# State-space layer and low-rank MLP on eight cores: order of mask, x-group and second-norm work in the first tile

## The edit

Four things are changed, all in the first tile. The masks of head pair q + 1 are made before the gates of pair q, partly between the evictions of the output group, and ScalarE's exponentials move in step. An x group runs with the contraction step k outside and the four row blocks inside, in PSUM banks 0 to 3 in place of 2 and 3; each of its weight places is then read in one stretch and given back on its own (`pe_xw`). The second tile's norm (its broadcast on TensorE, scales and copies) comes one x group later, and its row statistics are split between two output groups. GpSimd issues the broadcast for pair 3 before it loads more rows, ten weight parts earlier.

```diff
@@ -143,7 +143,7 @@
         sem(n) for n in ("pe_lnb", "pe_dt", "pe_bc", "pe_z", "pe_atm", "pe_btm", "pe_g"))
     pe_t, pe_p, pe_h, pe_q, pe_f, pe_xs, pe_y, pe_hinc, pe_o = (
         sem(n) for n in ("pe_t", "pe_p", "pe_h", "pe_q", "pe_f", "pe_xs", "pe_y", "pe_hinc", "pe_o"))
-    pe_zp, pe_xp, pe_op = (sem(n) for n in ("pe_zp", "pe_xp", "pe_op"))
+    pe_zp, pe_xp, pe_op, pe_xw = (sem(n) for n in ("pe_zp", "pe_xp", "pe_op", "pe_xw"))
 
     v_u = sem("v_u")
     v_pro, v_st, v_dg, v_na, v_bc, v_a, v_stk, v_gb = (
@@ -200,8 +200,9 @@
     stream = []
     for q in range(4):
         stream += [((dw, WZ + 4 * q + 2 * kh + fh), pe_z, 4 * q + 2 * fh + 2) for fh in range(2) for kh in range(2)]
-        stream += [((dw, WX + 8 * (q // 2) + 4 * h + 2 * kh + q % 2), pe_xs, 4 * q + 4)
-               for kh in range(2) for h in range(2)]
+        for i in range(4):
+            place = (dw, WX + 8 * (q // 2) + 4 * (i % 2) + 2 * (i // 2) + q % 2)
+            stream += [(place, pe_xw, 3 * q + i + 1) if i < 3 else (place, pe_xs, 4 * q + 4)]
         if q:
             stream += [((dw, WO + 4 * (q - 1) + i), pe_o, 4 * q) for i in range(4)]
     stream += [((dw, WO + 12 + i), pe_o, 16) for i in range(4)]
@@ -278,7 +279,7 @@
         def ln_broadcast(j):
             e.wait_ge(v_dg, j + 1)
             if j == 1:
-                e.wait_ge(v_h, 3)
+                e.wait_ge(v_h, 5)
             elif j:
                 e.wait_ge(v_f, 4 * (j - 1))
             e.matmul(ps(6), ones[:, 0:128], Wf[:, 0:512], start=True, stop=True)
@@ -308,8 +309,10 @@
                 n = 4 * q + i
                 if i % 2 == 0:
                     w = [slot(), slot()]
-                if i >= 2 or q == 1:
+                if i >= 2:
                     e.wait_ge(s_z, n - 1)
+                elif q == 1:
+                    e.wait_ge(v_xs, i + 1)
                 elif q >= 2:
                     e.wait_ge(v_o, 4 * (q - 2) + 3)
                 for k in range(8):
@@ -481,17 +484,23 @@
                 mm.then_inc(pe_f, 1)
 
         def x_group(q):
-            w = [slot(), slot(), slot(), slot()]
-            for c in range(NC):
-                n = 4 * q + c
-                if c >= 2 or q == 1:
-                    e.wait_ge(v_xs, n - 1)
-                elif q >= 2:
-                    e.wait_ge(v_o, 4 * (q - 2) + 4)
-                for k in range(8):
-                    mm = e.matmul(ps(2 + c % 2), uT[0][:, k, c * 128:(c + 1) * 128],
-                                  w[k // 2][:, (k % 2) * 512:(k % 2 + 1) * 512], start=(k == 0), stop=(k == 7))
-                mm.then_inc(pe_xs, 1)
+
+            for k in range(8):
+                if k % 2 == 0:
+                    w = slot()
+                for c in range(NC):
+                    if k == 0 and c < 2:
+                        e.wait_ge(s_z, 4 * q + 3 + c)
+                    elif k == 0 and c == 2 and q == 1:
+                        e.wait_ge(v_xs, 4)
+                    elif k == 0 and c == 2 and q >= 2:
+                        e.wait_ge(v_o, 4 * (q - 2) + 4)
+                    mm = e.matmul(ps(c), uT[0][:, k, c * 128:(c + 1) * 128], w[:, k % 2 * 512:(k % 2 + 1) * 512],
+                                  start=(k == 0), stop=(k == 7))
+                    if k % 2 == 1 and c == NC - 1 and k < 7:
+                        mm.then_inc(pe_xw, 1)
+                    if k == 7:
+                        mm.then_inc(pe_xs, 1)
 
         def ssm(j, q, b):
             n = 8 * j + 2 * q + b
@@ -524,7 +533,7 @@
                                   start=False, stop=True, skip_group_check=True)
             mm.then_inc(pe_y, 1)
             e.wait_ge(g_bw, 4 * j + q + 1)
-            if j + 1 < NT and (q, b) == ((0, 0) if j else (1, 1)):
+            if j + 1 < NT and (q, b) == ((0, 0) if j else (2, 1)):
                 e.wait_ge(s_rm, j + 2)
             for s in range(2):
                 for hh in range(2):
@@ -540,7 +549,7 @@
                 if c >= 2 or q == 3:
                     e.wait_ge(v_o, n - 1)
                 elif c == 0:
-                    e.wait_ge(s_z, 4 * (q + 1) + 4)
+                    e.wait_ge(v_xs, 4 * (q + 1) + 2)
                 else:
                     e.wait_ge(v_xs, 4 * (q + 1) + 4)
                 for n2 in range(2):
@@ -564,12 +573,12 @@
         z_group(2)
         ssm(0, 1, 0)
         x_group(2)
-        ln_broadcast(1)
         ssm(0, 1, 1)
         o_group(1)
         z_group(3)
         ssm(0, 2, 0)
         x_group(3)
+        ln_broadcast(1)
         ssm(0, 2, 1)
         ssm(0, 3, 0)
         o_group(2)
@@ -798,7 +807,7 @@
             e.wait_ge(pe_xs, n + 1)
             if c == 0 and 4 * j + q >= 2:
                 e.wait_ge(pe_hinc, 2 * (4 * j + q) - 2)
-            e.tensor_tensor(xs[q % 2][:, c, :], ps(2 + c % 2), bxb[:, q * 512:(q + 1) * 512],
+            e.tensor_tensor(xs[q % 2][:, c, :], ps(c), bxb[:, q * 512:(q + 1) * 512],
                             ALU.add).then_inc(v_xs, 1)
 
         def gate(j, q, b):
@@ -958,32 +967,50 @@
         all_masks(0, 0)
         for c in range(NC):
             xs_out(0, 0, c)
+        all_masks(0, 1)
         gate(0, 0, 0)
-        all_masks(0, 1)
         for c in range(NC):
             xs_out(0, 1, c)
         gate(0, 0, 1)
         residual(0)
-        for c in range(NC):
-            o_out(0, 0, c)
-        ln1(1)
+        o_out(0, 0, 0)
+        differences(0, 2)
+        o_out(0, 0, 1)
+        carries(0, 2)
+        masks(0, 2, 0)
+        o_out(0, 0, 2)
+        masks(0, 2, 1)
+        o_out(0, 0, 3)
+        row_stats(1, 0)
+        row_stats(1, 1)
         gate(0, 1, 0)
-        all_masks(0, 2)
         for c in range(NC):
             xs_out(0, 2, c)
         gate(0, 1, 1)
         e.drain()
+        o_out(0, 1, 0)
+        differences(0, 3)
+        o_out(0, 1, 1)
+        carries(0, 3)
+        masks(0, 3, 0)
+        o_out(0, 1, 2)
+        masks(0, 3, 1)
+        o_out(0, 1, 3)
+        row_stats(1, 2)
+        row_stats(1, 3)
+        row_scales(1)
+        row_diagonals(1)
+        gate(0, 2, 0)
         for c in range(NC):
-            o_out(0, 1, c)
-        gate(0, 2, 0)
-        all_masks(0, 3)
+            xs_out(0, 3, c)
+        gate(0, 2, 1)
         e.wait_ge(s_rm, 2)
         e.wait_ge(d_xf, 16)
-        for c in range(NC):
-            xs_out(0, 3, c)
-            scaled(1, c)
-        gate(0, 2, 1)
+        scaled(1, 0)
+        scaled(1, 1)
         gate(0, 3, 0)
+        scaled(1, 2)
+        scaled(1, 3)
         e.drain()
         for c in range(NC):
             o_out(0, 2, c)
@@ -1199,13 +1226,13 @@
         step_weights(0)
         silu(0)
         exps(0, 0)
+        exps(0, 1)
         silu(1)
-        exps(0, 1)
+        exps(0, 2)
         silu(2)
-        exps(0, 2)
+        exps(0, 3)
+        silu(3)
         ln_copies(1)
-        silu(3)
-        exps(0, 3)
         affine(1)
         for j in range(1, NT):
             softplus(j)
@@ -1342,13 +1369,13 @@
         spread(0, 2)
         for i in range(12, 18):
             combine(i)
+        spread(0, 3)
         load_rows(1, 2)
         load_rows(1, 3)
         weighted_b(0, 2)
         for i in range(18, 28):
             combine(i)
         load_features(1)
-        spread(0, 3)
         weighted_b(0, 3)
         for j in range(1, NT):
             spread_first(j)
```

## The program it belongs to

```python
normed = layer_norm(x, gamma, beta)                    # x: 8 x 4096 x 1024
zxbcdt = normed @ W_in + b_in                          # 1024 -> 2048 z, 2048 xs, 64 B, 64 C, 8 dt
dt = softplus(dt + dt_bias);  decay = exp(-dt * exp(A_log))
h_t = decay_t * h_(t-1) + dt_t * xs_t (x) B_t;  y_t = h_t . C_t       # 8 heads of 256, state 64
y = (y + D_skip * xs) * silu(z)
x = layernorm(2 * x + y @ W_out + b_out)
x = layernorm(x + gelu((x @ U1) @ V1 + b1) @ U2 @ V2 + b2)
```

## The kernel as it stood

| what | value |
|---|---|
| median of 3 runs | 4019.36 us (4018.87 to 4093.85) |
| profiled execution | 4021.45 us |
| its span on the slowest core | 4019.9 us |
| spans of the 8 cores | 4008.6 to 4019.9 us |
| TensorE matmul busy | 3879.6 us (97%) |
| VectorE busy | 1758.4 us (44%) |
| ScalarE busy | 579.3 us (14%) |
| GpSimd busy | 451.6 us (11%) |

### One profiled run, no edit

One profiled execution on the slowest core, in us unless ns is written; L12 is line 12 of the kernel. 1 busy time (PEld: TensorE's weight loads), 2 busy tenths in 40 slices (PEclk: granted clock), 3 DMA queues, 4 the chain that ended last, 5 costly groups with the idle time before them and its releaser, 6 DMA issues.

```text
span 4019.9 us, 39641 instructions; the slowest of 8 cores (4008.6 to 4019.9 us)
## 1 busy us (share of the span) xinstructions
PE 3879.6 (97%) x13088; PEld 2284.2 (57%) x13088; DVE 1758.4 (44%) x3450; ACT 579.3 (14%) x786; POOL 451.6 (11%) x590
## 2 busy tenths in 40 slices
PE   6878999999999999999999999999999999999987
PEld 2334465656656556556565556565665755655644
DVE  4332454445453454533535435444444345343333
ACT  1000021011212012020220102101121111201011
POOL 1775020000100011000100002000020000000000
PEclk9988999999999999999999999999999999999998
DMA  5996144443453434543444444444345343354322
GB/s 164 282 283 211 42 157 148 147 146 126 143 181 121 141 120 148 174 143 124 143 134 168 143 131 146 146 148 142 127 148 176 126 141 120 106 174 143 123 94 79
DMA packets 182485, 588.83 MB, mean 146 GB/s; under 512 B 20048, under 2 KB 36816, under 8 KB 182160
## 3 DMA queue, kind: packets, MB, share of 16 engines
q1 hardware_dynamic: 144352, 445.65, 33.2%
q0 software_dynamic: 36896, 138.56, 11.0%
q10 hardware_dynamic: 1040, 2.10, 0.2%
HBM read 539.96 MB, written 46.27 MB: 146 GB/s over the span
## 4 chain that ended last, share of the span: by engine, by line
PE 91%; DMA 3%; POOL 2%; DVE 2%; issue 1%; DVEq 0%; SPq 0%; ACT 0%; POOLq 0%; ACTq 0%
PE PS L351 17%; PE PS L394 17%; PE PS L367 17%; PE PS L448 11%; PE PS L457 10%; PE PS L436 3%; PE PS L479 3%; PE PS L513 3%; PE PS L549 2%; PE PS L523 2%; PE PS L531 1%; PE PS L317 1%; PE PS L515 1%; PE PS L302 1%; PE PS L492 1%; DMA wt<-uT 1%
## 5 line engine op out<-in xcount | busy, mean ns | idle before, releaser
L448 PE MATMUL PS<-PT,ring 128*128 128x512 f32 x1024 | 459.6, 593 | 7.9 <-ACT PT L1185 7.9
L850 DVE TENSOR_TENSOR r<-PS,r 128x1024 f32<-128x1024 f32 x196 | 240.0, 1225 | 395.8 <-PE PS L394 394.5
L351 PE MATMUL PS<-uT,ring 128*128 128x256 f32 x1792 | 401.9, 380 | 0.0
L394 PE MATMUL PS<-ring,sz 128*128 128x512 f32 x896 | 401.5, 597 | 0.0
L367 PE MATMUL PS<-ring,uT 128*128 128x512 f32 x896 | 392.5, 592 | 0.0
L351 PEld LDWEIGHTS PS<-uT,ring 128*128 128x128 f32 x1792 | 339.3, 190 | 59.9 <-issue 15.4
L448 PEld LDWEIGHTS PS<-PT,ring 128*128 128x128 f32 x1024 | 193.9, 190 | 207.5 <-issue 201.8
L351 PE MATMUL PS<-S,ring 128*128 128x256 f32 x1344 | 299.2, 379 | 0.0
L394 PE MATMUL PS<-ring,S 128*128 128x512 f32 x672 | 297.5, 592 | 0.0
L367 PE MATMUL PS<-ring,S 128*128 128x512 f32 x672 | 293.9, 592 | 0.0
L922 DVE TENSOR_TENSOR S<-Hs 128x256 f32<-128x256 f32 x128 | 54.6, 427 | 541.4 <-ACT Hs L1191 541.4
(11 more groups left out here) (156 smaller groups left out, 4104.0 us busy)
## 6 DMA issues: line engine op xcount, KB each, us to landing
ring<-wst SPq DMA_DIRECT2D x396, 512.0 KB, 4.1
ring<-wt SPq DMA_DIRECT2D x336, 512.0 KB, 4.0
ring<-wt SPq DMA_DIRECT2D x128, 256.0 KB, 3.5
ring<-wst SPq DMA_DIRECT2D x128, 192.0 KB, 4.1
abc<-scr POOLq DMA_DIRECT2D x32, 512.0 KB, 4.9
out<-r POOLq DMA_DIRECT2D x32, 512.0 KB, 5.6
S<-wst POOLq DMA_DIRECT2D x14, 1024.0 KB, 13.3
xst<-x POOLq DMA_DIRECT2D x28, 512.0 KB, 11.6
```

The lines of the kernel that those rows point to most:

```text
L351: mm = e.matmul(ps(bank, 256, i * 256), w[:, k * 256 + i * 128:k * 256 + (i + 1) * 128], operand(n, uT[j % 2], su, k, 4), start=(n in (1, ...
L394: mm = e.matmul(ps(bank + i), operand(n, sz[q % 2], sy, k, 2)[:, i * 128:(i + 1) * 128], w[:, k * 512:(k + 1) * 512], start=(n in (1, 2, 4 ...
L448: mm = e.matmul(ps(m % 4), w1[m // 4][:, o:o + 128], PT[:, k, :], start=(k == 0), stop=(k == 1))
L850: e.tensor_tensor(dst, p, dst, ALU.add).then_inc(v_op, 1)
```

## Timing with the edit

New time over old: 0.9897, so faster.

| | before | after |
|---|---|---|
| median | 4020.3 us (4 runs) | 3977.99 us (3977.39 to 3979.97, 4 runs) |
| ratio | 1 | 0.9897, 95% interval 0.9877 to 0.9916 |
| span of the slowest core | 4019.9 us | 3976.9 us |
| spans of the 8 cores | 4008.6 to 4019.9 us | 3968.8 to 3976.9 us |
| TensorE matmul busy | 3879.6 us | 3872.0 us |

What follows compares the result with a forecast made beforehand. TensorE (97% busy) was taken to bound the kernel. In the first tile 5 us kept before z group 2, the 30.9 us wait and 2.3 us of lower clock sum to about 38 off 4019.4: 3981 us, range 3962 to 4000.

Steps and rivals of the forecast that it cites:

- The waits that go: First tile: TensorE's two x-group waits for VectorE, 43.2 us together, and 8.8 us for weights before the first output group.
- The wait that comes: First output group: pair 2 masks await a broadcast landing about 213 us; the fourth row block waits some 18 us.
- The fear on the other side: Early weight traffic slows GpSimd, broadcast lands 20 us later, later needs slip: some 50 us lost for 38 won, 4031 us.
- this term of the sum: z group 2 starts about 233 us, not 238.29, behind the third eviction: 5 us kept of the first 21.
- 33.2 forecast: From z group 2 on: the 30.9 us x-group wait goes, with some 2.3 us of lower clock behind it.
- Slack of the later norm: The norm, moved one x group later, has over 50 us of slack.

## Afterwards

### Why the prediction was right, and where it was not

The forecast was 3981 us (3962 to 4000) and the kernel took 3977.99 us. The main cause of the 42 us: in the first tile TensorE no longer waits for VectorE in the x groups, 12.3 and 30.9 us before, nor 8.8 us for weights; a new wait of 19.95 us in the first output group takes part of it back. What brought the gain were the x group on four banks and the later norm. The masks one pair ahead cost time: with them alone put back the kernel took 3961.12 us.

- **The waits that go.** Forecast: both x-group waits and the weight wait. Right: after the change no x group waits, and the first output group starts at 179.23 us (forecast near 182, before 207.68). It is early because the x group before it began 4.1 us sooner (146.87 us, 150.95 before): in z group 1 a weight wait of 2.22 us and slower matmuls behind it (15.67 us for 32, 13.9 without a wait) went as well, which the forecast did not name. This gave nothing, as the fourth row block waited for the broadcast all the same.
- **The wait that comes.** Forecast: the pair 2 masks need a broadcast that GpSimd issues behind twelve weight parts (pairs of weights that it combines), at 201 us; it lands near 213. VectorE empties PSUM banks of the first output group, the evictions, behind and between pieces of these masks, and so the group's fourth row block waits some 18 us. Measured: issued at 203.61, VectorE goes on at 214.15, the wait is 19.95 us. Issuing the broadcast behind six parts and not twelve removed it: six undisturbed cores had spans of 3950.2 to 3955.3 us and not 3968.8 to 3976.6. The fear on the other side, a broadcast 20 us later, did not come: it was issued 2.4 us later than before.
- **The term that was sized wrong.** The forecast took 18.3 us from VectorE's first work on the pair 2 masks to the third eviction, as this work had taken in the kernel before, and 1.2 us for that eviction; z group 2 was to start behind it, near 233 us. It was 12.8 us (214.15 to 226.99), though the second eviction, 1.2 us, lies within. Part of the difference can be seen: four tensor-scalar operations took 1.0 us at 220.83, while GpSimd stood until 222.06 for a store, and 4.7 us at 294.80 before, with GpSimd's tensor operations beside them. The third eviction was over at 228.20 us and held nothing. TensorE itself was still at the fourth row block, slowed by its clock, and z group 2 started on its heels at 229.56. So this term of the sum was 238.29 - 229.56 = 8.7 us where 5 stood, and what set it was not what the forecast named.
- **What the sum left out.** The clock after the new wait: at a mean granted clock of 0.73 the 16 matmuls behind it took 9.68 us, not 6.9.
- **Luck in the rest.** From z group 2 to the second tile 33.4 us were saved ((501.65 - 238.29) - (459.55 - 229.56)), against 33.2 forecast. X group 2 with its wait and clock made 33.2 of it, as forecast (60.8 us before, 27.6 after). But the forecast had left out four small things, and they happen to balance on the slowest cores: the second output group lost a weight wait of 1.84 us and took 27.73 us and not 29.40, 3.6 us won in all; z group 2 got a weight wait of 0.75 us, and the last output group waited 3.44 us and took 29.20 (before 2.50 and 27.70), 3.4 us lost in all.
- **Slack of the later norm.** Forecast over 50 us. On the slowest core ScalarE's last feature copies began at 401.27 us and took 1.52 us, 56.8 us before the second tile's start. That the broadcast for pair 3 holds nothing was right too: the second output group ran its 64 matmuls in 27.73 us without a stop. What issuing it earlier is worth was not tried.
- **The step that failed: the attribution.** The forecast said that the masks one pair ahead take away the x-group waits. With the x group of two banks, masks ahead and later norm together did: no x group waited, and one undisturbed die had a median of 3980.3 us, before 4012.6. But a group on four banks asks for no eviction until its end, so 22 us of masks fit beside its 27.7 us on TensorE. And the long wait was mostly the norm's: VectorE had stood 34.98 us, until 277.15 us, for the rows that the norm reads, and with the norm alone moved the wait fell from 30.9 to 6.54 us. With the x group, the norm and the broadcast for pair 3 changed and the masks left where they were, the ratio was 0.9837 (0.9808 to 0.9865) against 0.9897 (0.9877 to 0.9916) for the full change, and the second tile started at 442.22 us and not at 459.55. The forecast priced the cost of the masks ahead, and still booked the gain to them. That cost was the late broadcast's: with the masks ahead and the broadcast six weight parts earlier, an undisturbed die had a median of 3952.3 us, against 3953.8 for the same die with the masks left where they were.
- **Parts do not add up.** The x group alone gave 22 us (ratio 0.9945). Taken out of the full change it cost 8 us (3980.3 against 3972.3, medians of the same die without a long stretch of low clock); taken out when the broadcast was early, 20 us (3972.6 against 3952.3; these two ran on different chips, but the second tile started 20 us later in the mean, too). The wait for the broadcast had hidden the weight waits.
- **How VectorE's masks get slow.** With the masks back in their old place, four scalar-tensor-tensor operations took 1.14 us at 170.59 and 5.00 us at 259.21. At 170.59 GpSimd had no tensor operation under way, only the issue of a store (170.26) and then a wait for it until 173.13; at 259.21 its tensor operations, 1.3 to 1.4 us each, ran beside them (259.76, 260.98 and 262.39). The Trainium skill, page "SBUF — State Buffer", section "SBUF: two separate sides", says that VectorE and GpSimd lock a shared pair of ports for whole instructions when VectorE reads two inputs there and GpSimd reads there too. The trace agrees in kind; no run here took GpSimd's work away to show that it is the only reason.

### What to carry to other kernels

When a wait is credited to one of several edits made together, ask which of the others would remove it as well, and run the change without each: here the edit that looked like the cure cost 17 us, and was worth nothing once its broadcast came in time. Before work is moved ahead of evictions, find the latest of its inputs, a queued load above all; an operation that waits in an in-order engine holds everything behind it. Accumulating into more banks, so that evictions fall due only at the end, gives the evicting engine a whole group's time for other work.

### What the hardware showed unexpectedly

A short stop of TensorE can be followed by a long stretch at a lower clock, on some cores and not on others of the same run. In the kernel with the early broadcast, the windows' columns are the span, busy and (count) of PE, PEld, DVE, ACT and POOL, then granted clock, DMA share and GB/s; core 0 first, then core 4:

```profile
220.00:300.00 80.00, 80.00 (x196) 37.45 (x195) 8.45 (x12) 5.44 (x8) 61.02 (x63) 0.81 0.96 307
300.00:385.00 85.00, 85.00 (x185) 37.84 (x184) 41.30 (x60) 5.51 (x6) 48.29 (x52) 0.82 0.64 210
```

```profile
220.00:300.00 80.00, 78.73 (x225) 37.54 (x223) 23.56 (x30) 6.08 (x7) 58.31 (x60) 1.00 0.95 309
300.00:385.00 85.00, 83.90 (x258) 41.69 (x259) 35.92 (x58) 9.74 (x14) 52.59 (x57) 1.00 0.74 239
```

Core 0 had waited 3.45 us at 210 us, core 4 not at all there; then core 0 ran at 0.81 to 0.82, between the two levels of 1.2 and 2.4 GHz, and its next two z groups took 33.72 and 33.78 us for 27.63. The stop alone does not do it: core 5 of the same run waited 3.70 us at the same place, had a mean clock of 0.89 from 205 to 220 us as core 0 had, and was at 1.00 from 220 us on. Core 0's span was 3983.2 us against core 4's 3950.2. Cores 2 and 3, of the same die as core 0, had the clock at 1.00 and spans of 3954.5 and 3951.1 us. The kernel before shows the same on cores 2 and 3: a z group of 33.78 us, a clock of 0.81 from 248 to 282 us; there core 3 waited only 14.8 us in its x groups, where core 0 waited 43.2, and was just as long (4019.8 and 4019.9 us). In the four runs of the full change the mean clock of both dies was 0.992 or 0.993. The Trainium skill, page "TensorE: Matmul & The Clock Gate", section "Seeing it yourself", names such a third state, 13/16 of the full clock for a whole die when three or more of its cores run dense matmuls. The 0.81 agrees with 13/16. The rest does not, and the measurements decide: all cores ran dense matmuls in every kernel here, most of the time at 1.00, and the 0.81 came in pairs of cores. In the kernel with the early broadcast these were cores 0 and 1 alone; in the one with the later norm alone, cores 0 to 5 had 0.81 from 350 to 440 us, and cores 6 and 7 had 1.00. What starts it was not settled.
